# An attention kernel's output projection cut into steps of one tile, spread over the next batch

## The edit

A product step is one tile of 128 tokens instead of two, so a batch has 16 steps instead of eight, and they stand eight slots apart instead of in every slot: they now reach into the tenth head of the next batch. VectorE adds 128x256 instead of 128x512 for each step and takes that tile's statistics one slot later. oT stays in use longer, so the outputs of batches 1 to 3 are fetched later (some two or three heads' outputs in one pass of SyncE's loop, where each pass had one), and the first half of a batch is normalised at its head 12 instead of head 9. At the end, the statistics of each of the last batch's tiles are taken right after that tile's addition, where all 16 stood behind all the additions.

```diff
--- before.py
+++ after.py
@@ -1067,9 +1067,9 @@
     PROLOGUE = PIECES + AHEAD
     TOP_AFTER = 3
     S_BANKS, O_BANK, W_BANK, W_BANKS = 4, 4, 5, 3
-    PRODUCTS = TB // 2
-    INVERT_AT, PRODUCT_AT, PRODUCT_EVERY = 12, TB + 13, 1
+    INVERT_AT, PRODUCT_AT, PRODUCT_EVERY = 12, TB + 13, 8
     STATS_AFTER = 1
+    PRODUCED = (PRODUCT_AT + (TB - 1) * PRODUCT_EVERY) // TB + 1
 
     def plan():
 
@@ -1081,13 +1081,12 @@
             if k % PIECES == PIECES - 1:
                 turns[(k - PROLOGUE) // GB + TOP_AFTER].append(k // PIECES)
         for b in range(B - 1):
-            for j in range(PRODUCTS):
+            for j in range(TB):
                 at = (b + 1) * H * TB + PRODUCT_AT + PRODUCT_EVERY * j
                 wide[at].append(("product", b, j))
-                for i in range(2):
-                    stats[at + STATS_AFTER + i].append(b * TB + j * 2 + i)
+                stats[at + STATS_AFTER].append(b * TB + j)
         first = [("max", k // PIECES, k % PIECES) for k in range(PROLOGUE)]
-        last = [("product", B - 1, j) for j in range(PRODUCTS)]
+        last = [("product", B - 1, j) for j in range(TB)]
         return first, wide, turns, stats, last
 
     FIRST, WIDE, TURNS, STATS, LAST_STEPS = plan()
@@ -1200,11 +1199,16 @@
                 if n >= H // C:
                     o_normed.ready(sp, (n // (H // C)) * GB - 1)
                 if n >= H:
-                    step_filled.ready(sp, NUMBER["product", n // H - 1, PRODUCTS - 1])
+                    step_filled.ready(sp, NUMBER["product", n // H - 1, TB - 1])
                 sp.dma_start(oT[at:at + HD, (n % H) // (H // C), :].rearrange("p (q t) -> p q t", q=GB),
                              o_rows[n].rearrange("(q r) t -> r q t", q=GB)[0:HD]).then_inc(o_loaded, 16)
                 sp.wait_ge(den_stored, (n + 1) * 16)
                 sp.dma_start(over[at:at + HD, :], den_rows[n:n + 1].broadcast_to([HD, N])).then_inc(o_loaded, 16)
+
+
+            FETCHED = [[] for _ in range(HEADS)]
+            for m in range(HEADS - 2):
+                FETCHED[max(m + 2, m // H * H + PRODUCED + m % H // 3 + m % H // (H // C) if m >= H else 0)].append(m)
 
             load_a(0)
             load_a(1)
@@ -1219,8 +1223,8 @@
                 if n >= 1:
                     store_out(n - 1)
                     load_den(n - 1)
-                if n >= 2:
-                    load_out(n - 2)
+                for m in FETCHED[n]:
+                    load_out(m)
                 if n + 1 < HEADS:
                     load_top(n + 1)
                 if n >= 1:
@@ -1256,9 +1260,8 @@
                         step_read.ready(dve, c)
                         top_ready.done(dve.tensor_reduce(top[:, :], pieces[:, n % 2, :, :], AX_X, ALU.max))
                 else:
-                    first = n * TB + index * 2
-                    x2 = core.x[:, first:first + 2, :].rearrange("p t n -> p (t n)")
-                    step_read.done(dve.tensor_tensor(x2, bank, x2, ALU.add))
+                    own = core.x[:, n * TB + index, :]
+                    step_read.done(dve.tensor_tensor(own, bank[:, 0:D], own, ALU.add))
 
             def invert(n):
                 dve.wait_ge(den_loaded, (n + 1) * 16)
@@ -1276,14 +1279,13 @@
                 if g >= TB and g % TB == INVERT_AT:
                     invert(g // TB - 1)
                 for tile in STATS[g]:
-                    step_read.ready(dve, NUMBER["product", tile // TB, (tile % TB) // 2])
+                    step_read.ready(dve, NUMBER["product", tile // TB, tile % TB])
                     tile_stats(order, core, [tile])
             invert(HEADS - 1)
             for one in LAST_STEPS:
                 step(*one)
-            for tile in range(T - TB, T):
-                step_read.ready(dve, NUMBER["product", tile // TB, (tile % TB) // 2])
-                tile_stats(order, core, [tile])
+                step_read.ready(dve, NUMBER[one])
+                tile_stats(order, core, [one[1] * TB + one[2]])
             finish_stats(order, core, var_ready, std_ready)
 
         @block.gpsimd
@@ -1310,10 +1312,14 @@
                     some = oT[:, half % C, q * GN:(q + 1) * GN]
                     o_normed.done(pool.tensor_tensor(some, some, over[:, q * GN:(q + 1) * GN], ALU.mult))
 
+
+            NORMALISED = [b * H + (H + 1 if second else H - 4 if b else H // C + 1) for b in range(B) for second in range(C)]
+
             split_top(0)
             for n in range(HEADS):
-                if n > 1 and n % (H // C) == 1:
-                    normalise(n // (H // C) - 1)
+                for half in range(HEADS // (H // C) - 1):
+                    if n == NORMALISED[half]:
+                        normalise(half)
                 if n + 1 < HEADS:
                     split_top(n + 1)
             normalise(HEADS // (H // C) - 1)
@@ -1364,13 +1370,11 @@
                 else:
                     if index == 0:
                         pe.wait_ge(gated, B)
-                    o_normed.ready(pe, (n * C + C - 1) * GB + index // 2)
-                    for j in range(2):
-                        to = bank[:, j * D:(j + 1) * D]
-                        tile = (index * 2 + j) * P
-                        for c_ in range(C):
-                            pe.matmul(to, oT[:, c_, tile:tile + P], w_gated[:, n, c_, :], start=(c_ == 0), stop=False)
-                        ins = pe.matmul(to, core.ones3[:, 0:P], bp3[:, n, :], start=False, stop=True)
+                    o_normed.ready(pe, (n * C + C - 1) * GB + index * P // GN)
+                    to, tile = bank[:, 0:D], index * P
+                    for c_ in range(C):
+                        pe.matmul(to, oT[:, c_, tile:tile + P], w_gated[:, n, c_, :], start=(c_ == 0), stop=False)
+                    ins = pe.matmul(to, core.ones3[:, 0:P], bp3[:, n, :], start=False, stop=True)
                 step_filled.done(ins)
 
             def free_bank(u):
```

## The computation

```python
q = split_heads(einsum('bgc,oc->bgo', x, Wq)); k, v = ...      # 4 x 16 heads x 2048 x 16
attn = softmax(einsum('bhqd,bhkd->bhqk', q, k) * scale, axis=-1)
o = einsum('bhqk,bhkd->bhqd', attn, v)                          # back to b, g, 256
out = einsum('bgc,oc->bgo', o, Wp) + bp
x = x + ga * out
h = layernorm(x) * (1 + cb) + sb
x = x + gb * ffn(h)
```

## The kernel as it stood

| | |
|---|---|
| time, median of 3 | 4358.36 us (4357.23 to 4363.04) |
| profiled execution's own time | 4364.2 us |
| its span | 4362.4 us |
| TensorE (PE) busy | 3985.4 us, 91% |
| VectorE (DVE) busy | 3836.2 us, 88% |
| ScalarE (ACT) busy | 2851.4 us, 65% |
| row maxima on VectorE, 4096 | 2542.9 us, 683 ns each |
| exponentials on ScalarE, 4096 | 2117.3 us, 604 ns each |

### Profiler output for the unedited kernel

One profiled execution on the slowest core, in us unless ns is written; L12 is line 12 of the kernel. 1 busy time (PEld: TensorE's weight loads), 2 busy tenths in 40 slices (PEclk: granted clock), 3 DMA queues, 4 the chain that ended last, 5 costly groups with the idle time before them and its releaser, 6 DMA issues. The chain is left out here.

```text
span 4362.4 us, 73343 instructions
## 1 busy us (share of the span) xinstructions
PE 3985.4 (91%) x25404; PEld 1560.5 (36%) x25404; DVE 3836.2 (88%) x6655; ACT 2851.4 (65%) x5590; POOL 548.6 (13%) x627
## 2 busy tenths in 40 slices
PE   7777567979999999999999999999999996799998
PEld 4544224622222223222223322222322222455555
DVE  6766785679999998999999999999899992899998
ACT  4443565718888886888887788888688883333333
POOL 1222333400000000000000000000000000333332
PEclk9888667969999999999999999999999998899999
DMA  3000002521221221122222121221122121000000
GB/s 118 1 0 0 0 0 88 189 80 40 63 55 51 63 55 51 47 60 58 53 59 56 47 56 53 61 57 52 45 61 58 52 53 33 8 14 15 13 14 16
DMA packets 268536, 206.85 MB, mean 47 GB/s; under 512 B 177195, under 2 KB 229169, under 8 KB 267188
## 3 DMA queue, kind: packets, MB, share of 16 engines
q1 hardware_dynamic: 268212, 202.71, 16.7%
HBM read 142.32 MB, written 59.24 MB: 46 GB/s over the span
## 5 line engine op out<-in xcount | busy, mean ns | idle before, releaser
L1254 DVE TENSOR_REDUCE a_pieces<-ps 128x1 f32<-128x512 f32 x4096 | 2542.9, 683 | 58.8 <-PE ps L1363 50.1
L1341 ACT ACTIVATE a_prob<-ps 128x512 f32<-128x512 f32 x4096 | 2117.3, 604 | 471.6 <-PE ps L1395 471.4
L1363 PE MATMUL ps<-a_ka,a_qa 48*128 48x512 bf16 x4096 | 1344.0, 387 | 22.7 <-DMA a_ka<-qk_parts 21.7
L1389 PE MATMUL ps<-a_qa,a_ka 48*128 48x512 bf16 x4096 | 1170.3, 380 | 14.1 <-ACT a_prob L1341 14.1
L1395 PE MATMUL ps<-a_qb,a_kb 50*128 50x512 bf16 x4096 | 1163.2, 378 | 3.5 <-DMA a_qb<-a_topT 3.5
L1412 PE MATMUL ps<-a_prob,a_vh 128*32 128x512 f32 x8192 | 1093.3, 606 | 0.7 <-ACT a_prob L1341 0.7
L1389 PEld LDWEIGHTS ps<-a_qa,a_ka 48*128 48x128 bf16 x4096 | 291.2, 94 | 987.1 <-ACT a_prob L1341 849.2
L1363 PEld LDWEIGHTS ps<-a_ka,a_qa 48*128 48x128 bf16 x4096 | 310.1, 94 | 366.7 <-DVE a_pieces L1254 240.0
L1395 PEld LDWEIGHTS ps<-a_qb,a_kb 50*128 50x128 bf16 x4096 | 292.4, 95 | 240.8 <-issue 5.1
L1759 PE MATMUL ps<-f_w_gu,f_xT 128*128 128x512 f32 (+1 forms) x768 | 334.9, 573 | 32.4 <-ACT f_xT L1586 32.4
L1303 POOL CAST a_top_hi<-a_top 128x16 bf16<-128x16 f32 x64 | 12.6, 197 | 2322.0 <-DVE a_top L1257 2322.0
(11 more groups left out here) (210 smaller groups left out, 3673.5 us busy)
## 6 DMA issues: line engine op xcount, KB each, us to landing
qk_parts<-p_parts SPq DMA_DIRECT2D x64, 384.0 KB, 2.9
a_qb<-qk_parts SPq DMA_DIRECT2D x128, 192.0 KB
a_kb<-qk_parts SPq DMA_DIRECT2D x384, 64.0 KB
a_qa<-qk_parts SPq DMA_DIRECT2D x128, 128.0 KB
a_ka<-qk_parts SPq DMA_DIRECT2D x128, 128.0 KB
o_rows<-a_o_raw SPq DMA_DIRECT2D x64, 256.0 KB, 13.4
x<-in_L_attn_x SPq DMA_DIRECT2D x4, 2048.0 KB, 15.0
v_rows<-p_v SPq DMA_DIRECT2D x16, 512.0 KB, 3.8
```

What stands on the lines that cost most here:

```text
L1254: step_read.done(dve.tensor_reduce(pieces[:, n % 2, index // GB, index % GB:index % GB + 1], bank, AX_X, ALU.max))
L1341: units_out.done(act.activation(prob[:, g % 2, q, :], ps[:, u % S_BANKS, :], ACT.Exp, scale=0.25))
L1363: ins = pe.matmul(bank, qa[rows, r, t * P:(t + 1) * P], ka[rows, r, key:key + GN], start=True, stop=True)
L1389: pe.matmul(to, ka[rows, r, keys], qa[rows, r, tokens], start=True, stop=False)
```

## Forecast, written ahead of the run

VectorE's row maxima were taken to bound ordinary slots of the second attention, TensorE those with product steps. From 4358 us, 8 for the tiles and 5 at the end came off and 1 for fetches was added: 4346 us, range 4334 to 4358.

## Measured

About level: a run takes 0.31% more time than it did.

The changed kernel takes 4367.44 us, the median of eight runs (4363.72 to 4376.51); the kernel before takes 4356.01 us in the eight runs that belong to the comparison (4345.57 to 4363.04). The ratio is 1.0031, with a 95% interval of 1.0019 to 1.0044: the change made the kernel slower, by some 11 us.

A forecast was written before the change was run, and what follows sets the result against it.

The forecast's parts named there:

- The later fetches would cost about 1 us in all: Ahead of the first half's normalisation: more fetches delay the next head's maxima about a microsecond, three times; 1 us overall.
- VectorE sets the pace of ordinary slots: Second attention, slots without product steps: VectorE's row maxima, busy 39.36 of 40 us, make a slot about 2.5 us.
- A spread tile, one projection step of 128 tokens in every eighth slot, would cost 1.1 us instead of 1.27: Product steps inside the loop: 48 tiles at 1.1 us instead of 1.27, a gain of 8 us; floor 0.7 us.
- The saving that was hoped for: Spread product steps: eight slots to use up TensorE's spare time, while VectorE works off up to two full banks.
- three banks: Spread product steps: the product occupies one bank, VectorE empties the others, adds in 0.36 us and waits again.
- The end would gain 5 us: Kernel's end: all but the last of 16 statistics (5.31 us) fit VectorE's 1.85 us waits between additions; 5 us gained.
- The strongest way to a slower end: Product steps: 48 interruptions for 24, each 0.5 us over the old price, 24 us: 4377 us; slower given 0.08.

## Review

### Why the prediction was wrong

The forecast was 4346 us and faster; the kernel came out at 4367 us and slower. The main cause is the later normalisation of the first half of a batch: on GpSimd it stands ahead of the splitting of the row maxima that TensorE needs for the next head, it waits for fetches that now end later, and TensorE waits with it, 5.55, 4.06 and 3.44 us in three heads (a head is 16 slots of one key tile each), which grew by 20.7 us together. Moved one head later, behind that splitting, with all else of the change kept, the kernel took 4345.8 us against 4355.4 before; put alone into the kernel before, the late fetch and normalisation made it 4371.3 us.

- **The later fetches would cost about 1 us in all.** This is the step that failed: "more fetches ahead of the first half's normalisation delay the next head's maxima by a microsecond or so, three times" (which would be 3 us and not 1 by its own words). It measured 20.7 us, against 4.0 us that the three heads with this normalisation lost in the kernel before (41.91, 42.14 and 41.74 us where 40.61 is ordinary): 16.7 us net. The delay was 3.7 us in the first of the three, from an issued store to the normalisation's start (21.9 us instead of 18.2): the load behind the store went out 1.5 us later, the fetches of two heads took 1.0 us more to issue than those of one, and the last landed 1.2 us later. Why the store and the last fetch were slower isn't shown. The kernel before already waited 1.23 us at this place, so nothing absorbed the delay. That wait stands in its trace; the prediction put a round number where a row could have been read. And behind the three waits TensorE ran on at a lower granted clock (0.54, 0.66 and 0.64 over the next 7 us), so 5.55 us of waiting cost 8.57.
- **VectorE sets the pace of ordinary slots.** Right. With VectorE's maxima cut to half the columns an ordinary head fell from 40.60 to 39.12 us.
- **A spread tile, one projection step of 128 tokens in every eighth slot, would cost 1.1 us instead of 1.27.** The old price was 1.39 us, by whole heads and not by the distance of two steps, and the new one is 1.41: no gain, where 8 us were forecast. The heads with steps took 0.2 us less in all, by a wait at a lower clock in the trace of the kernel before. The work in it was sized right, 0.7 us: VectorE is busy for 41.38 us in a head with two tiles and 39.97 in an ordinary one, half the difference being 0.70. What was mis-sized is VectorE's waiting, which the prediction named but put at 0.4 us: idle time rose from 0.63 to 2.05 us a head, 0.71 us a tile. One-tile steps put back into every slot cost 1.29 us each, so spreading didn't help. The saving that was hoped for, TensorE's time to spare, exists (0.74 us per tile: an ordinary head was 1.48 us shorter with VectorE relieved), but wasn't won back: after a tile VectorE has emptied its banks and waits for TensorE, and after that TensorE waits for VectorE again.
- **Whether three banks are what keeps the two from overlapping wasn't tried.** All eight PSUM banks are in use, and no run here has a fourth; that part of the explanation is argued from the waits in the rows and not shown.
- **The end would gain 5 us.** Right: from the last copy of outputs to the end of the last statistic it takes 37.06 us instead of 43.52, a gain of 6.5. The statistics fit into waits that shrank from 1.85 to 0.39 us, which is 4.9 us (5.31 less the last one's 0.43). The rest is partly chance: the old end took 42.08 us in the trace of the late fetch and normalisation alone.
- **The strongest way to a slower end, 48 interruptions at 0.5 us more than the old price.** It didn't happen: the price stayed. The slower end came by the term that was set down as 1 us.

The sum of the traces: 16.7 - 0.2 - 6.5 = 10 us slower, beside 11.4 us between the measured medians. The two profiled executions themselves (4364.2 and 4367.85 us) lie closer, since two parts that the change leaves alone were faster in the second: head 9 by 2.0 us, and all that comes before the first head's copy by 3.9.

With the normalisation moved the kernel took 4345.8 us, which is the forecast's number but not its reason: the tiles give nothing, and what makes it faster than the kernel before is the end (36.13 us in its trace, where the old end took 42.08 and 43.52), and the 4.0 us of waits at the old place of the normalisation, which are gone.

### What to carry to other kernels

Work that waits on a DMA chain, put into an in-order list ahead of something that a busy engine needs soon, passes its delay on, and all of it where something already waits behind it, as here; before moving it, look up in the trace whether anybody already waits behind it, and put it behind the urgent work, where here one number was worth 21.7 us. Spreading interruptions doesn't win back an engine's time to spare where two nearly full engines hand each other a few banks: cost such a step by the whole period with and without it, and size the waits from rows. A busier engine is no evidence of gain: VectorE was 67% busy in slots with the old steps and is 95% busy in heads with the spread ones, and the price of a tile stayed.

### What the runs showed of the hardware

After an idle stretch of 5.55 us TensorE's granted clock was 0.54 over the next 7 us, so mostly at 1.2 GHz instead of 2.4, and its 512-column matmuls stood in the timeline at 0.60 to 0.64 us instead of 0.38. After the idle 1.23 us in head 25 of the kernel before, the granted clock stayed at 1.00 over the next 7 us. The Trainium skill, "TensorE: Matmul & The Clock Gate", section "What's actually happening", says that the throttled state is the default and that activity releases it; the trace agrees, with 0.54 behind the wait and 1.00 in the stretch that follows it.

How long the wait was didn't decide it alone. The same transposition in head 33, first in the kernel before and then in the changed one, waited as long, and the granted clock over the next 7 us was 0.76 once and 1.00 once:

```profile
2370.67 0.28 PE L1401 MATMUL ps<-ident,a_top_pair 128*32 128x128 f32 x1 [1.55 <-POOL a_top_pair L1305]
2370.70:2377.70 7.00, 7.00 (x45) 1.81 (x45) 5.22 (x9) 4.50 (x9) 0.00 (x0) 0.76 0.02 4
...
2372.34 0.28 PE L1405 MATMUL ps<-ident,a_top_pair 128*32 128x128 f32 x1 [1.54 <-POOL a_top_pair L1307]
2372.40:2379.40 7.00, 7.00 (x52) 2.42 (x52) 6.27 (x11) 4.99 (x10) 0.00 (x0) 1.00 0.03 4
```

So a stall of a microsecond or two can cost more than its length, too: in the kernel before head 9 lost 3.35 us to a wait of 1.78, and head 25 lost 1.30 to one of 1.23.

Halving an operation of VectorE doesn't halve its time: the addition of 128x256 took 0.425 us where that of 128x512 took 0.69, and the maxima over 256 columns took 0.419 us where those over 512 took 0.68. The Trainium skill, "VectorE: DVE Perf Modes", section on the TRN2 errata, speaks of a fixed cost per instruction, and not a constant factor, for operations with a source in SBUF. The addition has x there beside its PSUM bank, and its two sizes agree, with 0.16 us (2 x 0.425 - 0.69) that doesn't scale. But the maxima, which read PSUM alone, leave the same 0.16 us (2 x 0.419 - 0.68), so the runs here don't tie it to SBUF.
